# Fp32 transposes in four column tiles, and a later start for one GpSimd product, in a recurrent mixture-of-experts step

## The diff under test

Each fp32 transpose of a step, until now one instruction in TensorE's transpose mode over the whole array, becomes four ordinary products with the identity as the moving operand: 32 columns of the data are the weights of each, and each writes 32 partitions of the result. Apart from this, GpSimd's product for the second group (`g == 1`) also waits until the first group's cell state of the next step is there, except in the last step.

```diff
+            def turn_in_strips(out, rows):
+
+                for q in range(4):
+                    strip = slice(32 * q, 32 * q + 32)
+                    m = pe.matmul(out[strip], rows[:, strip], ident, start=True, stop=True)
+                return m
+
             def turn(g, s):
 
                 pe.wait_ge(pair["o_ready"][g], s + 1)
-                pe.transpose(turned[g][:, 0:P], gt[:, g, 3 * P:4 * P], ident)
+                turn_in_strips(turned[g][:, 0:P], gt[:, g, 3 * P:4 * P])
                 pe.wait_ge(pair["c_ready"][g], s + 1)
-                pe.transpose(turned[g][:, P:2 * P], gt[:, g, 4 * P:5 * P], ident).then_inc(pair["tr_ready"][g], 1)
+                turn_in_strips(turned[g][:, P:2 * P], gt[:, g, 4 * P:5 * P]).then_inc(pair["tr_ready"][g], 1)
...
-            def weighted_state(g, s, par, half, in_half, count):
+            def weighted_state(g, s, par, half, in_half, count, end):
 
                 cols = slice(g * HALF, (g + 1) * HALF)
                 if g == 0:
                     pool.wait_ge(pair["c_in"][half], count)
                 pool.wait_ge(pair["low_ready"][g], s + 2)
+                if g == 1 and not end:
+                    pool.wait_ge(pair["c_ready"][0], s + 2)
                 pool.wait_ge(pair["mixed"][g], s + 1)
...
-                        weighted_state(g, s, par, u // 2 % 2, par, j * (16 * UNROLL // 4) + (u // 4 + 1) * 16)
+                        weighted_state(g, s, par, u // 2 % 2, par, j * (16 * UNROLL // 4) + (u // 4 + 1) * 16,
+                                       last and u == UNROLL - 1)
```

## What the kernel has to compute

```python
def _expert(x_seq, Wi, Wh, b, Wo, bo):
    def step(carry, xt):
        h, c = carry
        gates = xt @ Wi + h @ Wh + b
        i_, f_, g_, o_ = jnp.split(gates, 4, axis=-1)
        c = jax.nn.sigmoid(f_) * c + jax.nn.sigmoid(i_) * jnp.tanh(g_)
        h = jax.nn.sigmoid(o_) * jnp.tanh(c)
        return ((h, c), h @ Wo + bo)
    ...
    _, ys = jax.lax.scan(step, init, x_seq)
    return ys
...
expert_x = (mask[..., None] * flat_x[None, None]).reshape(K, E, S_, B_, I_)
...
y = jnp.einsum('ken,nk,keno->no', mask, rw, out)
```

## Where the time went without the edit

| | before |
|---|---|
| median of 3 runs | 726.32 us (723.53 to 727.45) |
| profiled execution, its own time | 725.47 us |
| span of the profiled execution | 723.7 us |
| TensorE matmul busy | 647.9 us (90%) |
| TensorE weight load busy | 295.3 us (41%) |
| VectorE busy | 541.9 us (75%) |
| ScalarE busy | 336.3 us (46%) |
| GpSimd busy | 306.8 us (42%) |
| granted TensorE clock, 200 to 700 us | 1.00 |

### Profiler output for the unedited kernel

The page is one execution under the profiler, slowest core; times in us unless marked ns, Lnnn a source line. Parts: engine busy times, 40 slices in busy tenths (PEclk is TensorE's granted clock), DMA queues, the critical chain, the costliest instruction groups (busy, mean ns, idle before and its releaser), DMA issues.

```text
span 723.7 us, 22043 instructions
## 1 busy us (share of the span) xinstructions
PE 647.9 (90%) x8262; PEld 295.3 (41%) x8262; DVE 541.9 (75%) x1710; ACT 336.3 (46%) x858; POOL 306.8 (42%) x570
## 2 busy tenths in 40 slices
PE   6866880755999999999999999999999999999996
PEld 2433640533334444444444444444444444444443
DVE  0578885874878787778787877878777877787784
ACT  1222223413555555555455555555555555555552
POOL 1064009940444444444444444444444444444452
PEclk9987685667999999999999999999999999999999
DMA  7950000002111111211111121111111111111110
GB/s 263 349 162 2 1 2 1 3 0 56 52 46 47 51 46 48 57 47 43 47 43 47 55 56 48 43 51 47 47 55 50 43 47 43 47 49 58 54 38 9
DMA packets 34190, 40.78 MB, mean 56 GB/s; under 512 B 7256, under 2 KB 19816, under 8 KB 34160
## 3 DMA queue, kind: packets, MB, share of 16 engines
q1 hardware_dynamic: 34160, 40.37, 17.9%
HBM read 39.12 MB, written 1.25 MB: 56 GB/s over the span
## 4 chain that ended last, share of the span: by engine, by line
PE 80%; DVE 11%; issue 4%; POOL 2%; ACT 2%; DMA 1%; SPq 0%; POOLq 0%; DVEq 0%
PE quad L388 26%; PE quad L375 25%; PE quad L396 9%; PE quad L398 8%; PE quad L419 5%; PE quad L264 2%; DVE mix L646 2%; DVE st L646 1%; DVE work L646 1%; PE quad L417 1%; PE quad L331 1%; PE quad L348 1%; POOL w L950 1%; PE quad L256 1%; DVE bn L670 1%
## 5 line engine op out<-in xcount | busy, mean ns | idle before, releaser
L549 ACT ACTIVATE work<-quad,unscale 128x384 f32<-128x384 f32 (+1 forms) x512 | 227.8, 470 | 78.0 <-PE quad L388 76.0
L969 POOL TENSOR_TENSOR hc<-work 128x128 f32<-128x128 f32 x256 | 140.7, 550 | 278.1 <-issue 140.3
L388 PE MATMUL quad<-w,h 128*32 128x512 f16 x3072 | 240.8, 382 | 0.1
L375 PE MATMUL quad<-w,xm 128*32 128x512 f16 x3072 | 233.5, 381 | 2.3 <-DVE xm L868 2.3
L554 ACT ACTIVATE work<-quad 128x128 f32<-128x128 f32 x256 | 71.1, 278 | 175.2 <-PE quad L398 175.0
L847 DVE SCALAR_TENSOR_TENSOR h<-quad,work 128x128 f16<-128x128 f32 x256 | 74.5, 291 | 75.0 <-ACT work L554 74.7
L830 DVE SCALAR_TENSOR_TENSOR work<-work 128x256 f32<-128x256 f32 x256 | 121.2, 474 | 3.2 <-ACT work L549 3.2
L974 POOL TENSOR_TENSOR mix<-hc 128x64 f32 (+1 forms) x256 | 100.2, 392 | 44.9 <-POOL hc L969 43.6
L388 PEld LDWEIGHTS quad<-w,h 128*32 128x32 f16 x3072 | 69.9, 94 | 120.1 <-DVE h L859 46.1
L859 DVE TENSOR_TENSOR h<-work,h 128x128 f16<-128x128 f32 x256 | 75.0, 293 | 26.7
L375 PEld LDWEIGHTS quad<-w,xm 128*32 128x32 f16 x3072 | 69.2, 96 | 61.7 <-issue 8.0
(11 more groups left out here) (142 smaller groups left out, 404.0 us busy)
## 6 DMA issues: line engine op xcount, KB each, us to landing
work<-scr_c SPq DMA_DIRECT2D x64, 256.0 KB, 3.1
work<-scr_m SPq DMA_DIRECT2D x64, 128.0 KB, 2.9
work<-in_patches_dram SPq DMA_DIRECT2D x4, 768.0 KB, 5.7
mix<-in_patches_dram SPq DMA_DIRECT2D x4, 768.0 KB, 7.5
w<-in_w_in_dram SPq DMA_DIRECT2D x1, 2048.0 KB, 12.6
mix<-in_w_in_dram SPq DMA_DIRECT2D x1, 2048.0 KB, 18.6
w<-in_w_hid_dram SPq DMA_DIRECT2D x1, 2048.0 KB, 21.9
out_dram<-h SPq DMA_DIRECT2D x16, 64.0 KB, 2.5
```

What stands on the lines that cost most here:

```text
L375: pe.matmul(gates(g, par)[32 * q:32 * q + 32], xm[:, par, part, 32 * e:32 * e + 32], w16[:, e, w, :], start=n == 0, stop=False)
L388: m = pe.matmul(gates(g, par)[32 * q:32 * q + 32], h16[:, 1 - par, part, 32 * e:32 * e + 32], w16[:, e, w, :], start=False, stop=n == 2)
L549: act.activation(gt[:, g, gates], gate_bank[g][par][:, gates], ACT.Tanh, scale=unscale[:, g:g + 1]).then_inc(pair[ready][g], 1)
L969: pool.tensor_tensor(hc[:, cols], hs[:, par, cols], cst_s[:, half, in_half * SEQ + g * HALF:in_half * SEQ + (g + 1) * HALF], ALU.mult).the ...
```

## Timing with the edit

New time over old: 1.037, so slower.

The changed kernel takes 752.38 us (752.04 to 752.76, 4 runs) against 725.41 us before, runs of both taken on the same chip: a ratio of 1.037 with a 95% interval of 1.035 to 1.040. It is 3.7% slower, 27 us.

What follows compares the result with a forecast made beforehand. The 128 recurrent steps of 4.08 us set the end. Minus 0.04 (second group) and 0.10 (first group) a step make minus 18 us, plus 5 for GpSimd's later sum, net minus 13: 713 us, between 696 and 732.

Steps and rivals of the forecast that it cites:

- The cell operation: First group's cell operation on VectorE: 0.43 us beside GpSimd's product, 0.28 with GpSimd idle; held back, it ends 0.15 us sooner.
- The drain in front of the second group's transposes: Second group's transposes and the drain at their edges: 0.48 us before, 0.44 as strips without a drain, minus 0.04 a step.
- The first group's cell transpose: First group's transposes, behind the cell operation: as strips their end goes back by some 0.05 us.
- The added wait's price once in eight steps: GpSimd's second-group sum ends about 0.5 us later; the output product waits for it, 15 times 0.35 us, plus 5 us.
- The rival that was named: Strips not side by side, 0.1 us more per transpose, first hidden state slowed by half: 750 us; slower given 0.22.

## Review

### Why the prediction was wrong: the strips lengthen the loop that sets the step

**The main cause.** The change replaced each full-array transpose by four products of 32 columns, called strips here. Strips in front of the output product, which uses the full array, raised that product's time from 0.25 to 0.42 us in every ordinary step (one with a single output product), and the product lies in the loop that sets the length of a step. That loop is: the second group's transposes, ScalarE's tanh, VectorE's work up to the first group's new cell state, the transpose of that cell, the output product, twelve input and four hidden products, and the second group's transposes again. In all the strips add 0.38 us to the loop. The added wait on GpSimd and the lost drain (the time in which products of one shape leave the array before another shape enters) take back 0.21. An ordinary step grows by 0.17 us, from 4.08 to 4.25, and such growth makes some three fifths of the 27 us. Most of the rest is TensorE's wait, once in eight steps, for the sum that GpSimd now makes later. With the strips and without the added wait the kernel took 759.08 us, with the added wait and without the strips 721.31, against 725.99 before.

The parts of the loop, from the starts of ScalarE's two tanh operations and the end of the first group's cell operation (medians of 70 ordinary steps of each kernel, us, worked out from the timelines):

| kernel | second tanh to cell ready | cell ready to first tanh | first tanh to second tanh | step |
|---|---|---|---|---|
| before | 2.06 | 0.42 | 1.60 | 4.08 |
| added wait alone | 1.92 | 0.42 | 1.60 | 3.94 |
| strips alone | 2.00 | 0.55 | 1.84 | 4.39 |
| added wait, strips in the first group alone | 1.93 | 0.55 | 1.73 | 4.21 |
| the change | 1.86 | 0.55 | 1.84 | 4.25 |
| the change, output products gathered elsewhere | 1.86 | 0.55 | 1.57 | 3.98 |

**The cell operation: right.** The forecast was that, with GpSimd held back, VectorE's cell operation falls from 0.43 to 0.28 us and takes 0.15 off a step. It fell to 0.29; with the added wait alone the step fell by 0.14 us, and the kernel went from 725.99 to 721.31 us. The Trainium skill, SBUF — State Buffer, section "SBUF: two separate sides", says that a VectorE operation with two SBUF inputs and a GpSimd operation that reads SBUF shut each other out of a shared pair of ports, for the whole instruction. The trace agrees that they hold each other up: 0.43 us beside GpSimd's product, 0.29 alone. It doesn't show one waiting for the other's end: before the change GpSimd's product ran from 404.91 to 405.55 us and the cell operation from 405.27 to 405.70, where 0.29 us begun at 405.55 would have ended at 405.84. The measurement decides.

**The drain in front of the second group's transposes: right in size, wrong as a gain.** The forecast took 0.48 us for the two transposes and their edges before, and 0.44 as strips. The chain shows 0.37 + 0.11 before and 0.44 after, with the eight hidden products behind them at 0.43. By itself that drain did go: eight hidden products took 0.54 us behind full-array transposes and 0.43 behind strips. But the two parts don't count alike. The transposes themselves end 0.07 us later (0.37 to 0.44), ScalarE's tanh begins some 0.04 later behind them (0.04 us after their end, now 0.07 to 0.08), and the loop hangs on that tanh. The 0.11 us that the hidden products save lets the next gates begin earlier, and only 0.07 us of gain reached the cell (1.93 to 1.86 in the table), since VectorE's own queue is then the last to be ready: in the step shown ScalarE has finished those gates at 437.53 us, and VectorE takes them at 437.65, right behind its operation before. So strips in the second group too made a step of 4.21 us one of 4.25: plus 0.04, where minus 0.04 was forecast.

**The first group's cell transpose: mis-sized.** Forecast, without a working: its end goes back by 0.05 us. Measured: from cell ready to the end of the transposes in the chain, 0.38 us as one transposing product and 0.48 as four strips, 0.10 more; to the start of the tanh 0.42 and 0.55, in every kernel that has strips there. In the step shown the second four of the eight instructions start 0.13 us after the first four (438.45 and 438.59), which is where the time lies; no run took it by itself.

**The output product: the step that failed.** The forecast's sum had nothing for it. It put a gain on the drain between the 32-column products and the full-array transposes, and never asked where the next change of shape would be. The output product is a full-array fp32 product right behind the first group's transposes. With full-array transposes ahead of it, its weights went in while they ran (the load started 0.09 us after the transpose's own), and it took 0.25 us; with strips ahead its weight load stood idle 0.20 us first, and it took 0.42. In the first group the edge between the shapes wasn't removed, it was moved from a place where TensorE waited for the cell anyway to one inside the loop. With strips in the first group alone the product is at 0.42 as well, and with the added wait and the old transposes at 0.25. With all eight products in a row, in one step of eight, each of the later seven takes 0.22, so the product isn't slow, its edge is. How much of that edge is drain and how much is a weight load that nothing hides, no run tells apart. The Trainium skill, TensorEngine Tiling (Array Packing), section "Key Properties", states that a change of tiling mode drains TensorE. The trace agrees, for both edges: the eight 32-column hidden products took 0.54 us behind full-array transposes and 0.43 behind strips, the full-array output product 0.42 behind strips and 0.25 behind full-array transposes.

The account of an ordinary step, by the table and the chains: cell operation -0.14, gates earlier -0.07, first group's cell transpose +0.10, output product +0.17, second group's transposes +0.07 and +0.04 until the tanh. The sum is +0.17, as measured (4.08 to 4.25); -0.14 was forecast.

**The added wait's price once in eight steps: mis-sized.** The added wait makes GpSimd's product for the second group wait for the first group's next cell. Forecast: GpSimd's sum is about 0.5 us later and TensorE waits 0.35 us more, 5 us in all. Measured with the wait alone, the step whose bias and output products need that sum at once went from 4.96 to 5.56 us while the others fell. In the changed kernel GpSimd's product of that step, which had begun 0.55 us ahead of the first group's transposes, begins 0.30 us after their start. Alone it is 0.18 us faster (0.64 to 0.46), and the other 0.67 goes into TensorE's wait almost whole (0.23 to 0.87 us), because TensorE had been waiting there already. Letting GpSimd go without the wait in that one step gave 10 us back (a ratio of 1.022 in place of 1.037).

**The rival that was named: its time came, its causes didn't.** The other side was given as 750 us, by strips that don't run side by side (0.1 us more for each of the four transposes) and by a first hidden state slowed by half. The 752 us are near that by luck. The strips do run side by side: eight instructions in about 0.22 us, as forecast, which is what one full-array fp32 product takes. The operation that makes the first group's hidden state took 0.29 us before and after. Nor do the rival's own terms give its time: 4 x 0.1 and 0.15 us less the forecast gain of 0.14 make 0.4 us a step, not 0.2. The time came from the edges of the strips, and the forecast named no such rival. The Trainium skill, TensorEngine Tiling (Array Packing), section "Restrictions", lists the fp32 transpose mode among the things that column tiling excludes. No run here tries that mode on strips. What the trace shows is the count of what stands in its place: 256 + 256 single instructions became 4096, two for each strip.

**Where TensorE's waiting misleads.** After the change TensorE waits 0.15 us in each step for the low part of the second group's hidden state, and that looks like a cause. With those products moved behind others, that wait went, the transposes behind them grew from 0.47 to 0.63 us, and the kernel took 752.27 us, as with the change. The trace of the changed kernel says so already: the weight load for the first group's cell starts 0.05 us after the cell is ready, in every step of the second to the fifteenth body, as it did before the change, so that TensorE reaches it early with or without the wait ahead of it. And with the output products out of the ordinary steps, 0.42 us came off TensorE's list and only 0.27 off the step, since a second loop, from the second group's gates through VectorE's queue and the first group's hidden state, holds it at 3.98 us.

### What to carry to other kernels

When products change between full-array and column-tiled shapes, list every change of shape in the order of the program, and ask of each whether the engine would be waiting there anyway; removing an edge in one place makes one in the next. In a recurrence, add up the loop through all engines and judge each gain by whether it shortens that loop, not by the engine's own list. Before delaying a side engine, look for the one step in which somebody needs its result at once, and leave that step out: here this is worth 10 us.

### What the runs showed of the hardware

- A full-array fp32 product behind 32-column fp32 products took 0.42 us, behind full-array transposes 0.25, behind its own kind 0.22.
- Four fp32 strips of 128x32 with 128 moving columns, eight instructions, kept pace at 0.22 us for a whole 128x128 transpose. Two transposes in a row in full-array transpose mode took 0.37 us, as strips 0.44.
